# Wq and Wk folded into one weight, biases folded in by a constant share of every channel, idle products begun at once

## The diff under test

Wq and Wk are both centred and turned, multiplied by each other once, and the result (with the scale of 1/8) is one block-diagonal weight, `wuv[:, 0]`. Each tile then has one projection `ut` in place of `qt` and `kt`, and the scores are products of `ut` with `x1t` itself. The biases enter the weights as 1/64 of the bias in every input channel; for that, VectorE subtracts the mean in `scale_1` (four operations for one) and ScalarE adds 1 to every channel when it copies `x1t`. The bias loads move from SyncE's queue to ScalarE's, and come once instead of once per half. The idle products at the start are 12 instead of 6, use the zeros as weights too, and no longer wait for GpSimd's constants.

```diff
@@ -58,12 +58,14 @@
         blur = sb("blur", [P, 3, P])
         blur_part = sb("blur_part", [P, 2, P])
         attn_w = sb("attn_w", [C, 3, C])
-        wqkv = sb("wqkv", [P, 3, P])
+        wqk_t = sb("wqk_t", [C, 3, C])
+        wuv = sb("wuv", [P, 2, P])
         centre = sb("centre", [C, P])
         centre_g = sb("centre_g", [C, P])
         exp_warm = sb("exp_warm", [P, 1])
-        bq_sb = sb("bq_sb", [P, 1])
-        bk_sb = sb("bk_sb", [P, 1])
+        one = sb("one", [P, 1])
+        bqk_sb = sb("bqk_sb", [C, 2])
+        bqk_c = sb("bqk_c", [C, 2])
         bv_sb = sb("bv_sb", [P, C])
         gamma_sb = sb("gamma_sb", [C, 1])
         beta_sb = sb("beta_sb", [C, 1])
@@ -91,8 +93,7 @@
         rstd1 = sb("rstd1", [P, J])
         xh1 = [sb(f"xh1_{i}", [P, 2, 2, C]) for i in range(2)]
         x1t = sb("x1t", [P, 2 * T])
-        qt = sb("qt", [P, 2 * T])
-        kt = sb("kt", [P, 2 * T])
+        ut = sb("ut", [P, 2 * T])
         v_sb = [sb(f"v_sb{i}", [P, J, C + 1]) for i in range(2)]
         top = [sb(f"top{i}", [P, J]) for i in range(2)]
         probs = sb("probs", [P, J, T])
@@ -149,7 +150,9 @@
         blocks_ready = sem("blocks_ready")
         blur_part_ready = sem("blur_part_ready")
         blur_ready = sem("blur_ready")
-        bq_scaled = sem("bq_scaled")
+        bqk_ready = sem("bqk_ready")
+        wqk_t_ready = sem("wqk_t_ready")
+        qk_folded = sem("qk_folded")
         centre_part = sem("centre_part")
         centre_ready = sem("centre_ready")
         attn_w_centred = sem("attn_w_centred")
@@ -173,9 +176,9 @@
         xh1_ready = sem("xh1_ready")
         x1_turned = sem("x1_turned")
         x1t_ready = sem("x1t_ready")
-        qk_done = sem("qk_done")
+        u_done = sem("u_done")
         v_done = sem("v_done")
-        qk_ready = sem("qk_ready")
+        u_ready = sem("u_ready")
         v_ready = sem("v_ready")
         scores_done = sem("scores_done")
         top_ready = sem("top_ready")
@@ -221,7 +224,7 @@
         o_ready = sem("o_ready")
         stored = sem("stored")
 
-        ATTN_LOADS, ATTN_BIAS_LOADS, FFN_LOADS, FFN_BIAS_LOADS, FFN_MAIN_LOADS = 3, 5, 2, 2, 3
+        ATTN_LOADS, ATTN_BIAS_LOADS, FFN_LOADS, FFN_BIAS_LOADS, FFN_MAIN_LOADS = 3, 3, 2, 2, 3
 
 
         BLUR_BANKS = (hidden, expert, expert, expert, expert)
@@ -261,10 +264,6 @@
             sp.dma_start(x_sb[T - 1:T, :, 0:2], rows[T - 1:T]).then_inc(x_ends, 16)
             sp.dma_start(x_sb[T - 1:T, :, 2], rows[T - 1:T, :, 1]).then_inc(x_ends, 16)
             load_group(1)
-            for half in (slice(0, C), slice(C, P)):
-                sp.dma_start(bq_sb[half], bq.unsqueeze(1)).then_inc(attn_bias_in, 16)
-                sp.dma_start(bk_sb[half], bk.unsqueeze(1)).then_inc(attn_bias_in, 16)
-            sp.dma_start(bv_sb[:], bv.unsqueeze(0).to_broadcast([P, C])).then_inc(attn_bias_in, 16)
             for g in range(2, len(GROUPS)):
                 load_group(g)
 
@@ -297,9 +296,10 @@
         def _(pool):
             nc.gpsimd.memset(centre[:], -1.0 / C).then_inc(zeroed, 1)
             nc.gpsimd.memset(minus_half[:], -0.5).then_inc(zeroed, 1)
+            nc.gpsimd.memset(one[:], 1.0).then_inc(zeroed, 1)
             for m in (ident, above, below, ident16, mask16):
                 nc.gpsimd.memset(m[:], 0.0).then_inc(zeroed, 1)
-            pool.wait_ge(zeroed, 7)
+            pool.wait_ge(zeroed, 8)
             for m, base in ((ident, 0), (ident16, 0), (above, 1), (below, -1)):
                 nc.gpsimd.affine_select(out=m[:], in_=m[:], compare_op=ALU.not_equal, fill=1.0, base=base,
                                         pattern=[[-1, P]], channel_multiplier=1).then_inc(consts, 1)
@@ -385,7 +385,10 @@
             act.dma_start(taps_sb[:], taps.unsqueeze(0).to_broadcast([P, 3])).then_inc(taps_in, 16)
             for i, w in enumerate((wq, wk, wv)):
                 act.dma_start(attn_w[:, i], w).then_inc(attn_in, 16)
-            act.wait_ge(zeroed, 7)
+            act.dma_start(bqk_sb[:, 0:1], bq.unsqueeze(1)).then_inc(attn_bias_in, 16)
+            act.dma_start(bqk_sb[:, 1:2], bk.unsqueeze(1)).then_inc(attn_bias_in, 16)
+            act.dma_start(bv_sb[:], bv.unsqueeze(0).to_broadcast([P, C])).then_inc(attn_bias_in, 16)
+            act.wait_ge(zeroed, 8)
             nc.scalar.activation(exp_warm[:], minus_half[:, 0:1], ACT.Exp)
             act.dma_start(w1_sb[:], w1.rearrange("e c h -> c e h")).then_inc(w1_in, 16)
 
@@ -415,8 +418,9 @@
             def take_x1(p):
                 act.wait_ge(x1_turned, p + 1)
                 if p >= 1:
-                    act.wait_ge(v_done, p)
-                nc.scalar.activation(x1t[:], scores[:, 1, 0:2 * T], ACT.Copy).then_inc(x1t_ready, 1)
+                    act.wait_ge(scores_done, p)
+
+                nc.scalar.activation(x1t[:], scores[:, 1, 0:2 * T], ACT.Identity, bias=one[:]).then_inc(x1t_ready, 1)
 
             def take_probs(t):
                 act.wait_ge(probs_turned, t + 1)
@@ -424,15 +428,11 @@
                     act.wait_ge(attn_done, t)
                 nc.scalar.activation(probs_t[:].rearrange("p j t -> p (j t)"), turned[:], ACT.Copy).then_inc(probs_t_ready, 1)
 
-            def take_qk(p):
-                act.wait_ge(qk_done, p + 1)
-                if p == 0:
-                    act.wait_ge(attn_bias_in, 16 * ATTN_BIAS_LOADS)
-                    act.wait_ge(bq_scaled, 1)
-                else:
+            def take_u(p):
+                act.wait_ge(u_done, p + 1)
+                if p >= 1:
                     act.wait_ge(scores_done, p)
-                nc.scalar.activation(qt[:], scores[:, 0, 0:2 * T], ACT.Identity, bias=bq_sb[:], scale=SCALE)
-                nc.scalar.activation(kt[:], scores[:, 0, 2 * T:4 * T], ACT.Identity, bias=bk_sb[:]).then_inc(qk_ready, 1)
+                nc.scalar.activation(ut[:], scores[:, 0, 0:2 * T], ACT.Copy).then_inc(u_ready, 1)
 
             def gelu(r, e):
                 act.wait_ge(hidden_done, E * r + e + 1)
@@ -455,7 +455,7 @@
                 take_probs(t)
                 gelu(r, 0)
                 gelu(r, 1)
-                take_qk(p)
+                take_u(p)
                 for e in range(2, E):
                     gelu(r, e)
 
@@ -464,12 +464,12 @@
             act.wait_ge(ffn_in, 16 * FFN_LOADS)
             nc.scalar.activation(beta_row[:], beta_sb[:].to_broadcast([C, P]), ACT.Copy).then_inc(row_ready, 1)
             take_x1(0)
-            take_qk(0)
+            take_u(0)
             take_w1(0)
             exps(0)
             take_probs(0)
             take_x1(1)
-            take_qk(1)
+            take_u(1)
             take_w1(1)
             take_x2(0)
             exps(1)
@@ -478,7 +478,7 @@
             share_gap(0)
             take_x1(2)
             take_probs(1)
-            take_qk(2)
+            take_u(2)
             gelu(0, 2)
             gelu(0, 3)
             gelu(0, 4)
@@ -506,8 +506,8 @@
             V = nc.vector
 
             V.memset(warm16[:], 0.0).then_inc(warm_ready, 1)
-            V.memset(wqkv[0:C, :, C:P], 0.0)
-            V.memset(wqkv[C:P, :, 0:C], 0.0)
+            V.memset(wuv[0:C, :, C:P], 0.0)
+            V.memset(wuv[C:P, :, 0:C], 0.0)
             for e in range(E):
                 V.memset(iota[:, e:e + 1], float(e))
             for i in range(2):
@@ -552,17 +552,17 @@
                 dve.wait_ge(rstd1_ready, n + 1)
                 if n >= 2:
                     dve.wait_ge(x1_turned, n - 1)
-                V.tensor_tensor(xh1[n % 2][:], batches(h_all, n).rearrange("p (s i) c -> p i s c", s=2),
-                                rstd1[:].rearrange("p (s i) -> p i s", s=2).unsqueeze(3).to_broadcast([P, 2, 2, C]),
-                                ALU.mult).then_inc(xh1_ready, 1)
+                for j in range(J):
+                    last = V.tensor_scalar(xh1[n % 2][:, j % 2, j // 2], h_all[:, J * n + j], mom1[:, j, 0:1],
+                                           rstd1[:, j:j + 1], ALU.subtract, ALU.mult)
+                last.then_inc(xh1_ready, 1)
 
             def take_v(p):
                 dve.wait_ge(v_done, p + 1)
                 if p >= 2:
                     dve.wait_ge(attn_done, p - 1)
-                V.tensor_tensor(v_sb[p % 2][:, :, 0:C].rearrange("p (s i) c -> p i s c", s=2),
-                                scores[:, 1, 2 * T:4 * T].rearrange("p (i s c) -> p i s c", i=2, s=2),
-                                bv_sb[:].unsqueeze(1).unsqueeze(1).to_broadcast([P, 2, 2, C]), ALU.add).then_inc(v_ready, 1)
+                V.tensor_copy(v_sb[p % 2][:, :, 0:C].rearrange("p (s i) c -> p i s c", s=2),
+                              scores[:, 1, 2 * T:4 * T].rearrange("p (i s c) -> p i s c", i=2, s=2)).then_inc(v_ready, 1)
 
             def greatest(p):
                 dve.wait_ge(scores_done, p + 1)
@@ -692,7 +692,7 @@
                 combine(d, 2)
                 combine(d, 3)
 
-            dve.wait_ge(zeroed, 7)
+            dve.wait_ge(zeroed, 8)
             dve.wait_ge(consts, 4)
```

(39 more changed lines are left out.)

## The program it belongs to

```python
h = maxpool(x, 2, stride 1, SAME); h = conv1d(h, taps of 3, the same for each channel); h = maxpool(h, 2, stride 2)   # 32 x 128 x 64
n = layernorm(h)                                       # no gain, no bias
Q = n @ Wq + bq;  K = n @ Wk + bk;  V = n @ Wv + bv    # 64 x 64 weights
attn = causal(Q @ K.T / sqrt(64));  h = h + softmax(attn) @ V
xn = layernorm(h) * gamma + beta
logits = xn @ Wr + br                                  # 8 experts, the best 2 weighted by a softmax
y = sum over e of w[e] * (gelu(xn @ W1[e] + b1[e]) @ W2[e] + b2[e])    # 64 -> 128 -> 64
h = h + y
```

## Baseline

| | |
|---|---|
| time, three runs | 147.34, 149.40, 149.71 us, median 149.4 us |
| profiled execution | 149.44 us, its span 147.4 us |
| TensorE (PE) busy | 138.6 us, 94% |
| VectorE (DVE) busy | 109.4 us, 74% |
| ScalarE (ACT) busy | 88.0 us, 60% |
| GpSimd (POOL) busy | 53.0 us, 36% |
| PE's share of the chain that ended last | 81% |
| one step of the main loop | 14.0 us (first router product at 60.01 and 74.04 us) |
| pair of blur products, 256 columns | 0.85 us at 10.09 us, 0.43 us at 12.95 us, in the chain |

### One profiled run, no edit

One profiled execution on the slowest core, in us unless ns is written; L12 is line 12 of the kernel. 1 busy time (PEld: TensorE's weight loads), 2 busy tenths in 40 slices (PEclk: granted clock), 3 DMA queues, 4 the chain that ended last, 5 costly groups with the idle time before them and its releaser, 6 DMA issues.

```text
span 147.4 us, 2609 instructions
## 1 busy us (share of the span) xinstructions
PE 138.6 (94%) x720; PEld 84.9 (58%) x720; DVE 109.4 (74%) x481; ACT 88.0 (60%) x164; POOL 53.0 (36%) x66
## 2 busy tenths in 40 slices
PE   0999999998999999999999999999999989989992
PEld 0377587466765754675477458645954545543391
DVE  3545589889996699679977988793889398985081
ACT  1311344186449985896689578939985986654200
POOL 7905600211133025702660285039014704909400
PEclk9999999999999999999999999999999999999997
DMA  3869950000092029013801460246027202906803
GB/s 86 206 132 248 246 107 4 0 0 0 4 226 59 4 77 216 0 36 105 188 0 42 136 151 0 44 135 150 2 47 223 62 0 89 223 17 158 165 1 71
DMA packets 15097, 13.50 MB, mean 92 GB/s; under 512 B 6188, under 2 KB 11052, under 8 KB 15084
## 3 DMA queue, kind: packets, MB, share of 16 engines
q1 hardware_dynamic: 13707, 12.23, 34.4%
q0 software_dynamic: 464, 0.80, 2.9%
q10 hardware_dynamic: 912, 0.31, 1.1%
HBM read 12.16 MB, written 1.18 MB: 90 GB/s over the span
## 4 chain that ended last, share of the span: by engine, by line
PE 81%; DVE 10%; POOL 3%; issue 2%; ACT 2%; POOLq 0%; DVEq 0%
PE expert L850 17%; PE hidden L836 11%; PE hidden L837 8%; PE mixed L916 5%; PE turned L803 4%; PE scores L893 3%; PE scores L877 3%; PE turned L902 3%; PE turned L958 2%; PE expert L814 2%; PE mixed L928 2%; PE turned L860 2%; PE scores L880 2%; PE scores L878 2%; PE mixed L947 2%
## 5 line engine op out<-in xcount | busy, mean ns | idle before, releaser
L443 ACT ACTIVATE g_sb<-hidden,b_f 128x512 f32<-128x512 f32 x64 | 40.7, 689 | 21.2 <-PE hidden L837 21.1
L850 PE MATMUL expert<-g_sb,w_sb 128*64 128x512 f32 x120 | 29.3, 605 | 0.4
L836 PE MATMUL hidden<-x2t,w_hi 128*128 128x512 f32 x64 | 29.0, 454 | 0.4 <-ACT g_sb L443 0.2
L320 POOL TENSOR_TENSOR rstd<-ve,minus_half 128x4 f32<-128x4 f32 x8 | 8.1, 1018 | 51.0 <-DVE ve L593 51.0
L837 PE MATMUL hidden<-x2t,w_lo 128*128 128x512 f32 x64 | 25.2, 394 | 0.0
L657 DVE SCALAR_TENSOR_TENSOR yw<-expert,b_sb,w_bc 128x512 f32<-128x512 f32 x30 | 21.3, 745 | 5.1 <-DMA w_bc<-w_dram 3.7
L836 PEld LDWEIGHTS hidden<-x2t,w_hi 128*128 128x128 f32 x64 | 12.0, 188 | 11.5 <-issue 9.4
L850 PEld LDWEIGHTS expert<-g_sb,w_sb 128*64 128x64 f32 x120 | 7.5, 135 | 12.8 <-issue 8.1
L316 POOL TENSOR_TENSOR rstd<-ve,minus_half 128x4 f32<-128x4 f32 x8 | 8.2, 1019 | 16.1 <-DVE ve L549 15.7
L337 POOL TENSOR_TENSOR y<-yw 128x512 f32<-128x512 f32 x7 | 9.0, 1290 | 11.6 <-DVE split L604 11.6
L837 PEld LDWEIGHTS hidden<-x2t,w_lo 128*128 128x128 f32 x64 | 12.1, 189 | 1.2 <-issue 0.2
(11 more groups left out here) (140 smaller groups left out, 249.4 us busy)
## 6 DMA issues: line engine op xcount, KB each, us to landing
w_bc<-w_dram SPq DMA_DIRECT2D x30, 256.0 KB, 4.6
x_sb<-in_x SPq DMA_DIRECT2D x3, 672.0 KB, 7.9
out<-h_all SPq DMA_DIRECT2D x8, 128.0 KB, 2.1
x_sb<-in_x SPq DMA_DIRECT2D x2, 336.0 KB, 3.9
w_bc<-w_dram POOLq DMA_DIRECT2D x2, 256.0 KB, 6.3
x_sb<-in_x SPq DMA_DIRECT2D x3, 90.0 KB, 8.5
w_sb<-in_L_ffn_W ACTq DMA_DIRECT2D x1, 256.0 KB, 6.3
w_sb<-in_L_ffn_W POOLq DMA_DIRECT2D x1, 256.0 KB, 4.3
```

The lines of the kernel that those rows point to most:

```text
L443: nc.scalar.activation(g_sb[r % 2][e][:], hidden[e % 2][:], ACT.Gelu, bias=b1_f[:, e:e + 1]).then_inc(g_ready, 1)
L836: MM(hidden[e % 2][:], w1_hi[:, e], x2t[r % 2][:], start=True, stop=False)
L850: last = MM(pair_bank(d, q)[half * C:(half + 1) * C], w2_sb[:, 2 * q + half], g_sb[d % 2][2 * q + half][:], start=True, stop=True)
```

## A guess before measuring

TensorE, busy 94% of the span and 81% of the chain, was taken to bound the kernel. Savings of 1.0 (start) + 0.9 + 0.2 (key projection) + 0.7 (steady steps) = 2.8 us gave 146.6 us, between 144.6 and 148.7.

## On the chip

The edit cost 4.9% of the run time.

The changed kernel takes 155.8 us (median of 4 runs, 154.6 to 158.4) against 148.4 us for the kernel before in the same session. The ratio is 1.049, with a 95% interval of 1.039 to 1.058: it is slower by about 7 us, where 2.8 us less were forecast.

What follows compares the result with a forecast made beforehand.

Steps and rivals of the forecast that it cites:

- The start gains 1.0 us: Start: xh1 of tile 0 begins near 13.4 instead of 14.62 us and takes 0.6 instead of 0.41 us; 1.0 us gained.
- the rival: Biases landing near 10 us cost 1.5 us, longer x1 copy and four xh1 operations 0.1 us a step; about 151 us; slower by over 2%: 0.05.
- The idle products bring the faster pace some 3 us sooner: Start, TensorE: twelve idle products begun at about 1.2 us; first blur products end well before 10.9 us.
- The dropped key projections of the first two tiles count 0.9 us, that of the third 0.2 us: Key projection: each tile loses a pair of products of 0.43 us; 0.9 us for the first two tiles, 0.2 us the third.
- The steady steps gain 0.15 us each: Five steady steps: 0.19 us slack before the third up product, x1 copy longer by its bias; 0.7 us in all.
- Four xh1 operations take 0.6 us and cost nothing in the steps: VectorE: xh1 takes 0.6 instead of 0.41 us, counted within the start's 1.0 us; no step cost in the sum.

Runs made afterwards that it cites:

- the kernel without the two causes: Changed kernel with biases as zeros, bias loads issued in their old place, and one multiplication for xh1 (mean not subtracted): 146.6 us, ratio 1.000 to the kernel before.

## Afterwards

### Why the prediction was wrong

The forecast was 146.6 us, from 2.8 us of savings; 155.8 us were measured.

**The main cause is that loads of the start land after they are needed.** It has two parts. The first is the fold itself: it needs the attention biases at about 6.8 us, and the last of them lands at 11.96 us, so that VectorE stands for 5.17 us and TensorE for 3.86 us. The second is the order of the loads: the change moves those of the biases from SyncE's queue, between x groups 1 and 2, to ScalarE's queue, ahead of W1 (the weights of the up products, 256 KB). W1, issued 2 us later while x group 2 is issued some 3 us sooner, then lands at 19.2 us instead of 9.7 us. With the bias loads issued where they were before and the biases taken as zeros, so that both parts are gone, the changed kernel took 149.4 us instead of 155.8 us, ratio 1.018 to the kernel before. The order alone is enough for a large loss: in the kernel before, with nothing but this move made (five small loads ahead of W1, where the changed kernel has three), the time was 154.7 us, ratio 1.054 (1.047 to 1.061). In its trace TensorE waited 1.65 us for W1 and then ran at a low granted clock.

The early need alone was not measured. In the kernel before the last bias lands at 11.4 us, so that the old order would not have spared the fold this wait. With the biases taken as zeros and the loads left in their new place, one of four executions took 151.7 us and three 159.4 to 161.0 us; in the trace of a long one TensorE waited 4.74 us for W1, the wait that had lain under the first. So the two parts overlap, and their shares stay open.

**The second cause is the four operations that make xh1.** They take 0.97 us where one took 0.41 us, and stand on VectorE ahead of the closing addition (the last sum of an older tile) that frees the bank of the attention products. With one multiplication in their place the changed kernel took 152.9 us instead of 155.8 us, and each of steps 4 to 6 was 0.56 us shorter. With the bias loads back in their old place and the biases as zeros, the same edit took the time from 149.4 to 146.6 us, ratio 1.000 (0.996 to 1.004) to the kernel before. Against the kernel before the two causes account for the whole loss; of the 2.8 us that were forecast as a gain, nothing shows in that ratio. A gain of the start is not ruled out by it: the router products of step 3 came 2.5 us sooner in that trace, and on another chip, where the kernel before took 149.1 us or more in every run, the same kernel with the x loads issued sooner took 146.8 us, ratio 0.980 (0.974 to 0.986).

Point by point:

- *The start gains 1.0 us, with xh1 of tile 0 (the first tile's normalised input of attention) at 13.4 us.* This step failed. It started at 18.25 us. The forecast saw that VectorE would wait for the biases, but took them to land early enough for 13.4 us, and had written the right event down only as the rival (landing near 10 us, 1.5 us lost). It was sized too small even there: 11.96 us and 3.6 us lost by step 3. That W1 would land late as well was put at nothing, neither in the sum nor in the rival. In the runs with zero biases nothing holds the fold, and xh1 starts at 12.8 to 13.4 us, so the engine part of the estimate was sound.
- *The idle products bring the faster pace some 3 us sooner.* Right for the pace: blur pairs at 0.43 us from 7.5 us on. No gain in time is shown for it: the kernel before with only this change had a ratio of 0.997 (0.991 to 1.003). In its profiled execution xh1 came 2.0 us sooner, but the clock stood at 0.50 from 19 to 22 us and most of the lead was gone by step 3; six of its ten executions had a higher mean clock and took 147.0 to 147.6 us.
- *The dropped key projections of the first two tiles count 0.9 us, that of the third 0.2 us.* Not seen apart. All that is left of the change without its two causes gives 146.6 us, and the early idle products alone give 147.6 us, on another chip; about 1 us for all three early tiles is possible, and not shown.
- *The steady steps gain 0.15 us each, because the slack in front of the third up product is 0.19 us.* This step failed too. The measured gain is nothing: five steps take 69.74 us with and without the key projection once xh1 is one multiplication. The forecast took ScalarE's GELU as the nearest limit. The nearer one was VectorE's closing addition, which in the kernel before ended at 92.34 us, with the attention products following at 92.49 us: 0.15 us, and that is no slack but the hand-over. With the projection gone and one xh1 multiplication, TensorE waits 0.29 us for that addition.
- *Four xh1 operations take 0.6 us and cost nothing in the steps.* Sized too small (0.97 us) and wrongly left off the path: they cost 0.56 us in each of the three steps in which a tile is scaled while another is closed, 1.7 us in all. The rival in the forecast had 0.1 us a step for this and the longer x1 copy together.

In the profiled execution of the changed kernel another 1.1 us were lost at the end, where the last write of the routing weights took 2.47 us against 1.40 us before. The kernel with four xh1 operations and the loads put back showed some of it (1.79 us), the one with one operation none. What sets it stays open.

### What to carry to other kernels

A small load has two costs that its bytes don't show: when it lands for the one who needs it, and which large loads it lets pass or holds back. Before a load is moved, or an operation that needs it is brought forward, list who needs what at which time, on every queue, and look for the wait that lies under the first one. Where one semaphore counts several loads, the first user waits for the last of them: here two small loads that it reads had landed 3 us before the third. A saving on the busiest engine is worth its time only up to the next hand-over: find for each bank the operation that frees it, and count what else stands in that engine's queue ahead of it.

### What the runs showed of the hardware

- **Two queues are not two equal shares.** W1 (256 KB, ScalarE's queue) took 5.8 to 6.6 us from issue to landing when it was issued at 3.4 us, or at 5.3 us with x group 2 (762 KB on SyncE's queue) issued at 7.6 us; it took 12.3 to 15.5 us when it was issued at 5.3 to 7.0 us, behind that group, issued at 4.2 us. The Trainium skill, "DMA: Bandwidth & Descriptors", section on queues, rings and completion order, says that each DMA engine takes turns between the queue rows with work, a packet at a time. If the two queues took equal turns by that rule, W1 would land after about twice its own bytes, an estimate of 2.5 us of transfer at the 210 GB/s that the windows of the changed kernel show from 14 to 16 us, whatever SyncE had issued before; the measured landing there, 13.9 us after the issue, is far behind that, and it decides. By what the earlier loads hold the later one back was not measured.
- **VectorE stands still while GpSimd works.** In one step of the changed kernel, the small subtraction of L617 began at 94.13 us and ended at 95.08 us, just after GpSimd's addition that ran from 93.78 to 95.05 us; the same operation on the same shape takes 0.17 us where no addition of GpSimd runs beside it. In steps 4 to 6 of three kernels (before, changed, and without the two causes) it took 0.25 to 0.95 us and ended within 0.04 us of the end of that addition each time. The Trainium skill, "SBUF — State Buffer", section on who interferes with whom, says that an operation of VectorE with two SBUF inputs contends with one of GpSimd that reads SBUF. The trace agrees. The length of the step follows that of the subtraction: 13.79, 14.17 and 14.52 us with 0.25, 0.61 and 0.95 us in the kernel without the two causes. No run took GpSimd's addition away.
- **Short operations are not cheap.** A pass over 64 columns per partition, with two scalars taken from SBUF, takes 0.22 us from one to the next; four of them take 0.97 us where one pass over 256 columns takes 0.41 us.
- **A busy TensorE can lose its clock.** In the run with only the idle products changed, PE was busy all the time from 16 to 22 us, yet the granted clock fell to 0.50 at 19 us, behind sixteen products of one column. In the kernel before, with the same products 2 us later, it stayed at 1.00, and so it did with them at 17.7 us in the profile of the kernel without the two causes. What sets it is open.
